# Issuing the loads of the next sample's modes from ScalarE's queue in the last two passes

### What does this kernel compute?

```python
# layer 0: 16 x 16 modes at either end of the rows, a 1x1 convolution beside them, then silu
X = _gn(x)
X_ft = rfft2(X)
out_ft[:, :, :16, :16] = einsum('bixy,ioxy->boxy', X_ft[:, :, :16, :16], w0)
out_ft[:, :, -16:, :16] = einsum('bixy,ioxy->boxy', X_ft[:, :, -16:, :16], w1)
x = x + silu(irfft2(out_ft) + X @ W_res + b_res)
# layer 1: 32 x 17 modes, no silu
X = _gn(x)
Xf = rfftn(X)
Yf[:, :16, :17] = einsum('xyij,bxyj->bxyi', kernel[:16, :17], Xf[:, :16, :17])
Yf[:, -16:, :17] = einsum('xyij,bxyj->bxyi', kernel[-16:, :17], Xf[:, -16:, :17])
x = x + irfftn(Yf)
```

### What was edited?

In both passes the load of the next sample's modes is taken out of SyncE's program and put into ScalarE's. In `pixels0` SyncE issued two groups of 8 transfers, in its chunks 5 and 6 of the first half; ScalarE issues four groups of 4, after its steps 20, 22, 24 and 26 of 32. In `pixels1` SyncE issued 4 transfers after the store of chunk 4; ScalarE issues them in one group at step 9 of 16, after its last copy of the half. The transfers themselves and what they wait for (`self.summed`) are as before.

```diff
--- before.py
+++ after.py
@@ -729,7 +729,6 @@
     STEPS = UNIT * SB
     SUB = 4
     TSLOTS, LAG = 8, 2
-    MODES_IN = {5: (0, 1), 6: (2, 3)}
     with Tiles(nc, "b") as t:
         x = t.sb("x", [P, SLOTS, J, WC * C])
         sl = t.sb("sl", [P, SB, BANK])
@@ -757,6 +756,7 @@
             high_at.append({first + 1 + APART * r + g: (r, g) for r in range(lay.RR) for g in range(lay.NG)})
             low_at.append({first + 2 + APART * r + g: (r, g) for r in range(lay.RR) for g in range(lay.NG)})
             assert max(low_at[-1]) < STEPS
+        Y_AT = {20 + 2 * g: g for g in range(lay.NG)}
         MODES_AT = {16 + 8 * n + i: (n, i) for n in range(2) for i in range(4)}
         KEEP_AT = {20: 0, 28: 1}
         AFTER = {"forward": 6, "square0": 4, "square1": 6, "t_copy": 7, "reduce0": 6, "reduce1": 8, "fold": 8, "total": 9}
@@ -825,8 +825,6 @@
                             sp.wait_ge(squared, 2 * (used + 1))
                             sp.wait_ge(x1_stored[used % SLOTS], 16 * (used // SLOTS) + 16)
                             load(v, ahead)
-                        if s in MODES_IN and new is not None:
-                            G.load(sp, new, MODES_IN[s])
                         if not (first and n == 0):
                             t_store(*before)
                         xt_next(b, n, 1)
@@ -935,6 +933,8 @@
                         if i in high_at[half] and not last:
                             G.high(act, *high_at[half][i], after, 1 - half)
                         later(b, half, i, first)
+                        if i in Y_AT and new is not None:
+                            G.load(act, new, (Y_AT[i],))
 
                 units(act, body)
                 for i in TAIL:
@@ -1121,6 +1121,7 @@
         APART, START = lay.NG, (0, STEPS - 1 - lay.NG * G.RR)
         sums_at = [{first + APART * r: r for r in range(G.RR)} for first in START]
         copy_at = [{first + 1 + APART * r + g: (r, g) for r in range(G.RR) for g in range(lay.NG)} for first in START]
+        Y_AT = max(copy_at[0]) + 1
         assert max(copy_at[1]) < STEPS
 
         with nc.Block() as block:
@@ -1133,8 +1134,6 @@
                         n = UNIT * half + s
                         sp.wait_ge(added, J * (PER * b + n + 1))
                         sp.dma_start(out_dram[b, n], x[:, n]).then_inc(stored[n], 16)
-                        if n == UNIT // 2 and b + 1 < B:
-                            G.load(sp, b + 1)
                         v, m = divmod(PER * b + n - LAG, PER)
                         if v >= 0 and v + 1 < B:
                             sp.wait_ge(stored[m], 16 * (v + 1))
@@ -1192,6 +1191,8 @@
                         if i in copy_at[half] and not last:
                             act.wait_ge(spectral, step)
                             G.copy(act, *copy_at[half][i], after, 1 - half)
+                        if i == Y_AT and new is not None:
+                            G.load(act, new)
 
                 units(act, body)
```

### Where does the old version spend its time?

The page is one execution under the profiler, slowest core; times in us unless marked ns, Lnnn a source line. Parts: engine busy times, 40 slices in busy tenths (PEclk is TensorE's granted clock), DMA queues, the critical chain, the costliest instruction groups (busy, mean ns, idle before and its releaser), DMA issues. The chain is left out here.

```text
span 2652.7 us, 55515 instructions
## 1 busy us (share of the span) xinstructions
PE 2185.3 (82%) x22630; PEld 1436.0 (54%) x22630; DVE 1445.8 (55%) x1213; ACT 1132.7 (43%) x1697; POOL 899.9 (34%) x388
## 2 busy tenths in 40 slices
PE   6999997368989989998898889975399778877977
PEld 1665566256666767767676666754244323432432
DVE  5887784245646656565565647553245345334434
ACT  6787682155646556564564646551111100100110
POOL 5786681025544445454454545450000000000000
PEclk8999997579999999999999999986555555555555
DMA  9998895368989989898998989985688988988987
GB/s 398 347 360 309 302 359 235 76 224 338 391 307 378 374 315 398 341 372 317 373 392 294 396 341 383 396 335 202 239 342 377 388 332 338 424 331 335 402 355 334
DMA packets 186199, 892.00 MB, mean 336 GB/s; under 512 B 34222, under 2 KB 57552, under 8 KB 101360
## 3 DMA queue, kind: packets, MB, share of 16 engines
q1 hardware_dynamic: 177312, 886.13, 85.3%
q10 hardware_dynamic: 8656, 2.57, 0.4%
HBM read 598.41 MB, written 290.20 MB: 335 GB/s over the span
## 5 line engine op out<-in xcount | busy, mean ns | idle before, releaser
L951 POOL TENSOR_TENSOR b_x<-b_x,b_sl 128x1024 f32<-128x1024 f32 x256 | 603.0, 2367 | 764.1 <-DMA b_x<-in_x 415.7
L970 DVE TENSOR_REDUCE b_part<-b_q 128x64 f32<-128x1024 f32 x256 | 498.7, 1959 | 147.1 <-ACT b_q L911 142.7
L884 PEld LDWEIGHTS b_z<-k_wscaled,b_xt 128*128 128x128 f32 x4096 | 563.2, 199 | 23.0
L884 PE MATMUL b_z<-k_wscaled,b_xt 128*128 (+1 forms) x4096 | 564.4, 283 | 0.0
L1180 DVE TENSOR_TENSOR x_x<-x_x,p_z 128x1024 f32<-128x1024 f32 x256 | 312.6, 1221 | 427.5 <-PE p_z L1104 427.5
L934 ACT ACTIVATE b_sl<-b_z 128x512 f32<-128x512 f32 x512 | 303.2, 595 | 436.9 <-PE b_z L884 376.4
L1104 PE MATMUL p_z<-p_g,k_inv_h 33*128 33x512 f32 x1024 | 460.8, 1079 | 1.2 <-ACT p_g L1085 1.2
L680 DVE SCALAR_TENSOR_TENSOR b_g<-b_g,k_signs,b_pg 34x512 fp32r<-34x512 f32 x256 | 188.8, 750 | 346.4 <-ACT b_g L675 343.4
L1085 ACT ACTIVATE p_g<-p_pg 128x512 f32<-128x512 f32 x128 | 76.0, 597 | 628.0 <-PE p_pg L1077 544.5
L703 PE MATMUL b_z<-b_g,k_inv_h 98*128 98x512 f32 x512 | 257.6, 503 | 98.8 <-ACT b_sl L934 78.1
L333 POOL TENSOR_TENSOR a_red<-a_red,a_q 128x1024 f32<-128x1024 f32 x120 | 288.4, 2404 | 46.0 <-ACT a_q L295 36.9
(11 more groups left out here) (72 smaller groups left out, 1343.4 us busy)
## 6 DMA issues: line engine op xcount, KB each, us to landing
w_arena<-in_x SPq DMA_DIRECT2D x128, 1024.0 KB, 6.0
b_xt<-in_xt SPq DMA_DIRECT2D x256, 512.0 KB, 12.1
b_x<-in_x SPq DMA_DIRECT2D x128, 1024.0 KB, 12.0
x<-b_x SPq DMA_DIRECT2D x128, 1024.0 KB, 13.9
x_x<-x SPq DMA_DIRECT2D x128, 1024.0 KB, 22.0
out<-x_x SPq DMA_DIRECT2D x128, 1024.0 KB, 24.1
m_w<-in_w SPq DMA_DIRECT2D x17, 1024.0 KB, 6.4
t<-b_ts SPq DMA_DIRECT2D x256, 66.0 KB
```

The costliest lines, as they stand in the source:

```text
L884: mm = nc.tensor.matmul(z[:, i % 2, c * P:(c + 1) * P], xt[:, m % TSLOTS, j, c * P:(c + 1) * P], k["wscaled"][:, b], start=False, stop=Tru ...
L951: nc.gpsimd.tensor_tensor(here, here, sl[:, J * a:J * (a + 1)], ALU.add).then_inc(added, 1)
L970: nc.vector.tensor_reduce(part[:, BLK * (s % SUB) + a], q[:, a].rearrange("p j (w c) -> p c (j w)", c=C), AX.X, ALU.add).then_inc(reduced, 1)
```

### How fast was the old version?

| | |
|---|---|
| time, median of 3 runs | 2649.6 us (2645.67 to 2650.14) |
| the profiled execution's own time | 2654.47 us |
| its span in the profile | 2652.7 us |
| TensorE busy over the span | 2185.3 us (82%) |
| VectorE, ScalarE, GpSimd busy | 1445.8, 1132.7, 899.9 us |
| chain that ended last, by engine | DMA 15%, PE 9%, SyncE's queue 3% |
| of it waiting for `p_y` / for the stores of `out` | 8% / 7% |
| second pass, TensorE: line 1104 / line 1077 busy | 460.8 us / 145.4 us |
| bulk transfers, issue to landing: first pass `b_x` / second pass `out` | 12.0 us / 24.1 us |

### What happened to the run time?

The kernel now needs 2.9% more time.

The kernel after takes 2722.66 us (median of 4 runs, 2718.05 to 2740.25) against 2649.87 us before: ratio 1.0288, 95% interval 1.0239 to 1.0338. It is slower by 73 us. The profiled execution took 2718.05 us, its span is 2716.2 us; the two profiled executions differ by 63.5 us, and this is what the traces can account for.

What follows compares the result with a forecast made beforehand. The prediction took the DMA engines, fed by SyncE's in-order queue, to set the pace where the change acts. Gains of 60 us (second pass) and 20 us (first pass) made 80 us off 2649.6 us: 2570 us, between 2525 and 2612 us.

Steps and rivals of the forecast that it cites:

- the hole in the DMA came from SyncE's long issues: Second pass: four p_y loads hold SyncE's in-order queue 4.2 us each, starving the DMA; hole 12.3 us a sample, 86 us.
- a share of 0.12 means two engines which carry the modes beside x: Second pass: modes seem to go through two of 16 engines, still carrying them beside x, so not all 86 us returns.
- 60 us regained instead of 86: Second pass: estimated gain of 60 us from moving the modes' loads, out of a hole of 86 us in 7 samples.
- a move to a queue of its own costs nothing in the second pass: Second pass: ScalarE has ample idle time, so its issues of the modes' loads cost nothing.
- ScalarE's issues in the first pass cost 0.82 us each, 13 us a sample, mostly hidden: First pass: 16 issues of 0.82 us on ScalarE, 13 us a sample, between silu steps; some delay hides under the DMA.
- a gain of 20 us: First pass: net gain of 20 us, from a hole of 8.3 us a sample (58 us in 7) against ScalarE's issues.
- The prediction's case for slower: First pass: ScalarE's issues cost 1.11 us each, in line with TensorE, 124 us, hole staying: 2714 us; slower's chance 0.04.

### Why was the prediction wrong?

**Main cause.** The loads of the modes are small, but each of them runs on one DMA engine in the second pass and on two in the first, because of their shape (17 rows; a leading dimension of 2). Put on ScalarE's queue, their packets alternate with those of x on that engine: 68 packets that start every 0.466 us instead of every 0.16 us leave x two thirds of the engine's time for 32 us a sample. A chunk of x has landed only when all engines have brought their share, and SyncE waits for the store of four chunks earlier before it issues on: 516 us in 111 waits, against 332 us in 77 before. So the other engines run dry several times a sample, where before they ran dry once. The second pass grew from 755 to 804.5 us. In sum the engines are not idle for longer by this (65 us in the mean of the 16, against 92 us before); they are busy for longer, 739 us against 663 us, as a packet of x takes 363 ns instead of 319 ns. With each load of the second pass split into 16 rows and 1 row, and nothing else changed, the second pass took 655.5 us, and the whole kernel 2573.64 us instead of 2722.66 us. The same split with the loads left on SyncE's queue gave a second pass of 657.2 us: with the modes on all engines the move costs nothing there. With only the second pass's loads moved and not split, the kernel took 2698 us; when SyncE waited for the store of eight chunks earlier instead of four, it took 2657 us, and so nearly all of the loss was back. The first pass's loads moved alone cost the other 20 us.

**That the hole in the DMA came from SyncE's long issues.** This is the step that failed. The prediction saw issues of 4.2 us and a DMA share of 0.12 beside them, and concluded that the issues starve the DMA, so that another queue would fill the hole. Cause and effect were the other way round: the one engine was still behind from the previous sample's modes, the rest had finished, and the issue was held by that backlog. With SyncE still issuing at the old place, but each load split so that it goes to all engines, the median issue was 0.31 us, the share 1.01, and the time 2559 us.

**That a share of 0.12 means two engines which carry the modes beside x.** Half right, and priced too low. The packets show one engine, and in five microseconds of the hole the share is 0.06, one engine in 16. It was taken for a discount, 60 us regained instead of 86; it was the bound itself. The engine's own work in a sample is 32 transfers of 8 packets at 0.309 us and 68 packets at 0.164 us, 79 + 11 = 90 us of the 94 us that a sample took. So, by this estimate, at most some 4 us a sample could come back on any queue.

**That a move to a queue of its own costs nothing in the second pass, as ScalarE is idle there.** Right for ScalarE, whose issues took 0.27 us. But the queues share the engines. In order behind x, the modes' packets ran in one block of 15 us; in turn with x they took 32 us, and TensorE still waited 53 us for them. The Trainium skill, in "DMA: Bandwidth & Descriptors", section "Queues, rings and completion order", says that each engine takes turns between the queues it has work for, a packet at a time; the trace agrees, with one packet of the modes and one of x in turn. It gives about 9 to 17 descriptors as typical for a packet; the recorded turns here are single runs of 4,224 B and 8,192 B.

**That ScalarE's issues in the first pass cost 0.82 us each, 13 us a sample, mostly hidden.** The figure was taken from issues made before the first pass had any bulk transfer in flight. In flight with x the median was 0.67 us, but single issues took up to 8.3 us, and ScalarE was held 30 us a sample (207.3 us in 7 samples); the silu waited 155 us for it, against 15 us before. With only the first pass's loads moved, the time rose by 20 us, where a gain of 20 us had been forecast. With these loads also split so that they spread over the engines, twice as many issues held ScalarE for 12.9 us a sample, and the time fell to 2560 us. How much of the 20 us is ScalarE's and how much the two engines' is not separated: the split removes both.

**The prediction's case for slower.** Its 2714 us is near the 2722.66 us measured, but by luck: it put a loss of 124 us on ScalarE's issues and kept the second pass's gain of 60 us. Measured alone, the first pass lost 20 us and the second lost 41 us.

**What stays open.** Why an x packet takes longer when the engines stop and go (363 ns in the mean, with single ones of over 1,500 ns) is not settled, and with it the last link of the loss in the second pass; what is shown is that it goes when the loads are spread. The long ones come in bursts where the number of packets in flight has dropped and rises again: in one stretch of 2 us in which it fell to one, the packets that started took 937 ns in the mean. Whether that is the cost of a cold start or a conflict between loads and stores in memory wasn't tried.

### What carries over to other kernels?

Before a small transfer is moved to another queue, see how many DMA engines carry it: packets that run one after another, or a DMA share of about one sixteenth in a hole, are one engine's work, and then the shape of the transfer is to be changed, not its queue. A long issue can be the sign of a full engine and not the cause of an empty one, as the 4.2 us here, which fell to 0.31 us once the loads went to all engines. An issue measured with nothing else in flight (0.82 us here) is no price for one beside bulk transfers (up to 8.3 us). A wait for a whole transfer is a wait for its slowest engine, so a small transfer on one engine can hold up every large one that is spread over all. And a higher DMA share is no gain by itself: here it rose from 0.88 to 0.92 while the pass became longer, because each packet took longer.

### What did the runs show of the hardware that was not expected?

A transfer of 17 rows of 4,224 B took one DMA engine; split into 16 rows and 1 row, the same bytes cost so little that x went at 424 GB/s beside them, with 311 ns a packet. On one engine, packets of two queues alternated one for one (0.466 us from one packet of the modes to the next, 0.164 us of it its own and the rest the length of one packet of x). An issue on ScalarE's queue took up to 8.3 us while the modes went through two engines beside x; with the loads split so that they spread, none took more than 1.8 us. The same packets of x, 8,192 B each, took 319 ns in the mean in one kernel and 363 ns in the other, with a median of 309 ns in both. The granted clock in the second pass stayed at 0.50, the lower level of 1.2 GHz, even where TensorE was busy for 100 of 100 us.
